# First head's sums behind seven mixing products instead of nine, with the general loop, the maxima and the transposed rows moved up

### Which function is being tuned?

```python
def gat_conv(x, src, dst, W, a_src, a_dst, b):          # 4 heads of 192, three layers, all on x1
    h = (x @ W).reshape(N, H, C)
    as_n = (h * a_src).sum(-1)
    ad_n = (h * a_dst).sum(-1)
    e = jax.nn.leaky_relu(as_n[src] + ad_n[dst], 0.2)
    m = jax.ops.segment_max(e, dst, num_segments=N)
    p = jnp.exp(e - m[dst])
    s = jax.ops.segment_sum(p, dst, num_segments=N)
    alpha = p / (s[dst] + 1e-16)
    return jax.ops.segment_sum(alpha[:, :, None] * h[src], dst, num_segments=N).reshape(N, H * C) + b
...
x1 = relu(xn @ W_ah + b_ah)
xs = [relu(gat_conv(x1, ...)) for each layer]
gnn = relu(concatenate(xs, axis=1) @ W_out + b_out)
...
# mix: 12 heads of 64 channels
q, k = l2_norm over nodes of (xn @ w_q), (xn @ w_k)
D_inv = 1 / (N + sum over nodes of q * k)
attn_matrix = q * k * D_inv
y = (v * k) * attn_matrix
mix = y @ w_proj + b_proj
```

### What was edited?

The step list is reordered: of the mixing products one stands ahead of the transpose `asT 1`, seven instead of nine stand ahead of the first head's sums, and two stand between the next heads; the transposes `mzT 1` and three steps around v, scores and av change places. The general loop is made by VectorE one chunk earlier, and the second chunk behind `trips`. The maxima of heads 0 and 1 begin in the last h products, tile by tile. ScalarE copies the transposed rows of `mzT` ahead of that step's softmax parts, and in two mixing steps it takes the weight splits later. GpSimd's transfers are reordered to fit. No arithmetic is added or removed.

```diff
                 (0, 1): lambda: (x_step("bounds", width=1, where=[4, 5]), x_step("xnT", 3, where=[2, 3])),
-                (0, 2): lambda: x_step("xnT", 4, where=[6, 7]), (0, 3): lambda: (x_step("trips", width=1, where=[4, 5]), use_banks(0, 1, 2, 3, 6, 7))}
+                (0, 3): lambda: (x_step("xnT", 4, where=[6, 7]), x_step("trips", width=1, where=[4, 5]), use_banks(0, 1, 2, 3, 6, 7))}
     use_banks(0, 1, 4, 5)
...
     x_step("countT", NT - 1)
-    x_step("asT", 1)
     fs = [("mix", f, part) for f in range(KC) for part in range(3)]
...
     agg = lambda j: mark("agg", j)
-    ft(6)
+    ft(1)
+    x_step("asT", 1)
+    ft(2)
     x_step("mzT", 0)
-    ft(3)
+    ft(4)
     agg(0)
...
     agg(1)
-    ft(1), gt(0, 0, 0), gt(0, 0, 1), gt(0, 0, 2)
+    ft(2), gt(0, 0, 0), gt(0, 0, 1), gt(0, 0, 2)
+    x_step("mzT", 1)
     agg(2)
-    x_step("mzT", 1)
     ft(1)
     agg(3)
-    ft(1), gt(0, 1, 0), gt(0, 1, 1), gt(0, 1, 2)
+    ft(2), gt(0, 1, 0), gt(0, 1, 1), gt(0, 1, 2)
     agg(4)
...
                 t_step("qk", u, g, t)
+    f_step("v", 0)
     x_step("scores")
     x_step("expert_biasT", width=1)
-    f_step("v", 0)
     f_step("v", 1)
     f_step("v", 2)
+    f_step("v", 3)
     x_step("wT")
-    f_step("v", 3)
-    for hp in range(4):
+    f_step("v", 4)
+    for hp in range(5):
         x_step("av", hp)
-    f_step("v", 4)
-    x_step("mT", 0)
-    x_step("av", 4)
-    x_step("mT", 1)
     f_step("v", 5)
-    x_step("mT", 2)
+    for t in range(3):
+        x_step("mT", t)
     x_step("av", 5)
...
 AGG_AT = [i for i, s in enumerate(STEPS) if s[1] == "agg"]
-FIRST_MIX = next(i for i, s in enumerate(STEPS) if s[1] == "mzT")
-
-
-MAX_AFTER = {("mix", 0, 0): (0,), ("mix", 0, 1): (1,), ("mix", 1, 0): (2,), ("mix", 1, 1): (3, 4),
-             ("mzT", 0): (5,), ("mix", 2, 2): (6,), ("mix", 3, 2): (7,),
-             ("wo", 0, 0, 1): (8,), ("wo", 0, 0, 3): (9,), ("agg", 5): (10,), ("wo", 0, 1, 2): (11,)}
+FIRST_SOFT = next(i for i, s in enumerate(STEPS) if s[4] == ("mix", 1, 2))
+
+
+MAX_AFTER = {("h", 2, 1, 0): ((0, 0, NT - 1),), ("h", 2, 1, 2): ((1, 0, NT - 1),), ("countT", NT - 1): ((0, NT - 1, NT), (1, NT - 1, NT)),
+             ("mix", 0, 1): ((2, 0, NT), (3, 0, NT)), ("mix", 1, 1): ((4, 0, NT),), ("mix", 1, 2): ((5, 0, NT),),
+             ("agg", 0): ((6, 0, NT),), ("agg", 1): ((7, 0, NT),), ("wo", 0, 0, 1): ((8, 0, NT),), ("wo", 0, 0, 3): ((9, 0, NT),),
+             ("agg", 5): ((10, 0, NT),), ("wo", 0, 1, 4): ((11, 0, NT),)}
+MAXED = [(j, d) for s in STEPS for j, d0, d1 in MAX_AFTER.get((s[1], *s[2]), ()) for d in range(d0, d1)]
+assert len(MAXED) == NHD * NT
 AS_HEADS = ((0, GH), (GH, NHD))
...
 SUMS_FIRST = {(4, 2): 7}
-MIXED_AT = {2: 3}
-MIX_AT = {1: 3, 4: 4, 10: 5}
-Y_AT = {1: 3, 6: 4}
+MIXED_AT = {3: 3}
+MIX_AT = {0: 2, 1: 3, 4: 4, 10: 5}
+Y_AT = {0: 2, 3: 3, 6: 4}
...
             ops[AGG_AT[j - 1]] += "a"
-        lo = AGG_AT[j - 1] + 1 if j else FIRST_MIX + 1
+        lo = AGG_AT[j - 1] + 1 if j else FIRST_SOFT
         between = range(lo, AGG_AT[j] + 1)[:-1] or range(AGG_AT[j], AGG_AT[j] + 1)
...
                 if j >= 2:
-                    pool.wait_ge(head_maxed, NT * (j - 1))
+                    pool.wait_ge(head_maxed, MAXED.index((j - 2, NT - 1)) + 1)
                 pool.dma_start(as_row[:, j % 2, :], as_scr[j:j + 1, :].to_broadcast([128, N])).then_inc(asrow_loaded[j % 2], 16)
...
-            store_as(1)
             for q in hs_stored:
...
             load_as_row(2)
-            mix_factors(0)
             load_as_row(3)
+            store_as(1)
             load_h(0)
             load_h(1)
-            store_y(0)
+            mix_factors(0)
             pool.wait_ge(row_stored, 32)
             load_as_row(4)
-            mix_factors(1)
-            load_as_row(5)
             store_mz(0)
...
             load_rows(1)
+            store_y(0)
+            load_as_row(5)
+            mix_factors(1)
             store_y(1)
...
             load_as_row(7)
-            mix_factors(2)
-            store_y(2)
             pool.wait_ge(hs_summed, 2 * NT * L)
...
             for si, (kind, name, args, n0, job) in enumerate(STEPS):
-                if si != FIRST_MIX + 1 and name != "gT":
+                late = (name, *args) in (("mix", 4, 1), ("mix", 5, 0))
+                if late:
+                    softmax_parts(SOFT[si][:-1])
+                elif name not in ("gT", "mzT"):
                     softmax_parts(SOFT[si])
-                if kind in "FTH":
+                if kind in "FTH" and not late:
...
                     free(act.activation(row_t[0:r, :], tsp(b, r), ACT.Copy), job)
+                    if name == "mzT":
+                        softmax_parts(SOFT[si])
                 elif name == "mix":
...
                         wait_freed(act, job)
+                        if late:
+                            softmax_parts(SOFT[si][-1:])
+                            pump(pump_at(kind, name, args, n0))
                         if args not in SQUARE_AT.values():
                             square_sum(part)
-                        if si == FIRST_MIX + 1:
-                            softmax_parts(SOFT[si])
                 elif name == "gT":
...
-            def head_max(j):
+            maxed = [0]
+
+            def head_max(j, d0, d1):
                 layer, h = divmod(j, GH)
-                dve.wait_ge(asrow_loaded[j % 2], 16 * (j // 2 + 1))
-                for d in range(NT):
-                    if NT * j + d >= 2:
-                        dve.wait_ge(head_maxed, NT * j + d - 1)
-                    dve.tensor_tensor_reduce(out=junk[:, (NT * j + d) % 2, :], in0=mask[:, d, :], in1=as_row[0:TT, j % 2, :], scale=1.0,
+                if d0 == 0:
+                    dve.wait_ge(asrow_loaded[j % 2], 16 * (j // 2 + 1))
+                if j < 2:
+                    dve.wait_ge(mask_ready, d1)
+                for d in range(d0, d1):
+                    n = maxed[0]
+                    maxed[0] += 1
+                    assert MAXED[n] == (j, d)
+                    if n >= 2:
+                        dve.wait_ge(head_maxed, n - 1)
+                    dve.tensor_tensor_reduce(out=junk[:, n % 2, :], in0=mask[:, d, :], in1=as_row[0:TT, j % 2, :], scale=1.0,
                                              scalar=NEG, op0=ALU.add, op1=ALU.max, accum_out=mx[:, d, h:h + 1]
...
                     dve.tensor_copy(trips_i[:, :], bsm[0:1, 5:6]).then_inc(trips_ready, 1)
+                    make_chunk(1)
                 elif name == "chunk":
...
                         trips = dve.value_load(trips_i[0:1, 0:1], min_val=1, max_val=UNITS)
-                    if c == CHUNKS - 1:
+                    if c == CHUNKS - 2:
...
                         make_chunk(0)
-                        make_chunk(1)
                 elif name == "ah":
...
                     relu_lo_part(f1_lo[:, k, 0:N], f1_hi[:, k, 0:N])
+                    if args == (L - 1, 1, 2):
+                        mixed_rows(KC - 1)
                 elif name == "h":
...
                             head_sums(SUMS_FIRST[f, part])
-                        if f not in MIXED_AT.values():
+                        if f not in MIXED_AT.values() and f < KC - 1:
                             mixed_rows(f)
                 elif name == "agg":
+                    if args[0] not in SUMS_FIRST.values():
+                        head_sums(args[0])
                     if args[0] in MIXED_AT:
                         mixed_rows(MIXED_AT[args[0]])
-                    if args[0] not in SUMS_FIRST.values():
-                        head_sums(args[0])
                 elif name == "wo":
...
                 if (name, *args) in MAX_AFTER:
-                    for j in MAX_AFTER[(name, *args)]:
-                        if j == 0:
-
-                            dve.wait_ge(mask_ready, NT)
-                            wait_filled(dve, ("countT", NT - 1))
-                        head_max(j)
+                    for j, d0, d1 in MAX_AFTER[(name, *args)]:
+                        head_max(j, d0, d1)
...
```

### Where does the old version spend its time?

One profiled execution on the slowest core, in us unless ns is written; L12 is line 12 of the kernel. 1 busy time (PEld: TensorE's weight loads), 2 busy tenths in 40 slices (PEclk: granted clock), 3 DMA queues, 4 the chain that ended last, 5 costly groups with the idle time before them and its releaser, 6 DMA issues.

```text
span 1231.4 us, 20269 instructions
## 1 busy us (share of the span) xinstructions
PE 1174.2 (95%) x7875; PEld 1144.5 (93%) x7875; DVE 735.4 (60%) x1490; ACT 553.8 (45%) x866; POOL 162.7 (13%) x236
## 2 busy tenths in 40 slices
PE   7898999899699999999999999999999999999997
PEld 7787899898698899999998999999999999999996
DVE  6887868877586746376332677523752465237743
ACT  5754534465736746122124258414741475137610
POOL 3022433431211201013001010100000000000000
PEclk9998999999899999999999999999999999999998
DMA  6433555552542523633224452222222222222211
GB/s 160 128 92 90 132 132 152 169 140 61 124 123 64 143 66 102 181 90 94 77 65 138 104 149 84 66 77 78 77 78 77 78 78 77 78 67 75 67 38 63
DMA packets 142982, 121.08 MB, mean 98 GB/s; under 512 B 12269, under 2 KB 133483, under 8 KB 142892
## 3 DMA queue, kind: packets, MB, share of 16 engines
q1 hardware_dynamic: 126108, 79.60, 22.8%
q0 software_dynamic: 15568, 37.94, 11.8%
q10 hardware_dynamic: 1216, 2.29, 0.6%
HBM read 106.74 MB, written 12.93 MB: 97 GB/s over the span
## 4 chain that ended last, share of the span: by engine, by line
PE 80%; DVE 7%; issue 5%; ACT 4%; DMA 2%; POOL 2%; DVEq 0%; SPq 0%; ACTq 0%; POOLq 0%
PE ps L957 51%; PE ps L968 20%; PE ps L1060 5%; PE ps L980 1%; PE ps L1103 1%; DVE w_lo L1602 1%; DVE junk L1679 1%; DVE prob L1660 1%; DMA rows<-mz_scr 1%; PE ps L1161 1%; ACT w_hi L1306 1%; DVE oh_s L1727 1%; DMA as_row<-as_scr 1%; DVE stats L1619 0%; ACT prob L1325 0%
## 5 line engine op out<-in xcount | busy, mean ns | idle before, releaser
L957 PE MATMUL ps<-f_hi,w_hi 128*128 128x314 f32 x1008 | 244.6, 312 | 5.8 <-DVE t_fm L1907 4.4
L957 PE MATMUL ps<-f_hi,w_lo 128*128 128x314 f32 x1008 | 240.6, 308 | 0.0
L957 PE MATMUL ps<-f_lo,w_hi 128*128 128x314 f32 x1008 | 240.6, 308 | 0.0
L1602 DVE TENSOR_TENSOR w_lo<-w_raw,w_hi 128x768 fp32r<-128x768 f32 x185 | 176.0, 976 | 32.5 <-ACT w_hi L1306 31.9
L968 PE MATMUL ps<-w_hi,f_hi 128*125 128x384 f32 x540 | 186.5, 345 | 1.2 <-DVE f_lo L1703 1.1
L968 PE MATMUL ps<-w_lo,f_hi 128*125 128x384 f32 x540 | 183.1, 339 | 0.0
L968 PE MATMUL ps<-w_hi,f_lo 128*125 128x384 f32 x540 | 182.9, 339 | 0.0
L957 PEld LDWEIGHTS ps<-f_hi,w_hi 128*128 128x128 f32 x1008 | 173.5, 191 | 8.3 <-DVE t_fm L1907 4.7
L957 PEld LDWEIGHTS ps<-f_lo,w_hi 128*128 128x128 f32 x1008 | 173.1, 191 | 0.0
L957 PEld LDWEIGHTS ps<-f_hi,w_lo 128*128 128x128 f32 x1008 | 172.3, 190 | 0.0
L1547 ACT ACTIVATE w_hi<-w_raw 128x768 fp32r<-128x768 f32 x90 | 73.4, 838 | 164.9 <-PE ps L957 164.9
(11 more groups left out here) (275 smaller groups left out, 1562.5 us busy)
## 6 DMA issues: line engine op xcount, KB each, us to landing
w_raw<-in_L_ffn_proj_w_dram SPq DMA_DIRECT2D x48, 384.0 KB, 3.4
w_raw<-in_L_ffn_fc_w_dram SPq DMA_DIRECT2D x47, 384.0 KB, 3.6
w_raw<-in_L_ffn_W_w_dram SPq DMA_DIRECT2D x24, 384.0 KB, 3.7
rows<-mz_scr POOLq DMA_DIRECT2D x24, 312.5 KB, 5.5
w_raw<-in_L_gnn_W_dram SPq DMA_DIRECT2D x18, 384.0 KB, 4.7
w_raw<-in_L_mix_w_qkv_dram SPq DMA_DIRECT2D x18, 384.0 KB, 5.0
w_raw<-in_L_gnn_W_out_dram SPq DMA_DIRECT2D x18, 384.0 KB, 4.4
h_scr<-h_st POOLq DMA_DIRECT2D x30, 188.5 KB, 5.4
```

The lines of the kernel that those rows point to most:

```text
L957: ins = pe.matmul(ps[:, b + o:b + o + HT], w, x[:, k, c0:c0 + HT], start=(k == 0 and i == 0), stop=(k == nk - 1 and i == 2))
L1602: return dve.tensor_tensor(w_lo[:, n_slot, :], w_raw[:, n_raw, :], w_hi[:, n_slot, :].bitcast(F32), ALU.subtract)
```

### How fast was the old version?

| | before |
|---|---|
| time, median of 3 runs (lowest to highest) | 1233.09 us (1233.07 to 1239.44) |
| the profiled execution's own time | 1233.26 us |
| its span | 1231.4 us |
| TensorE (PE) busy | 1174.2 us, 95% |
| VectorE (DVE) busy | 735.4 us, 60% |
| ScalarE (ACT) busy | 553.8 us, 45% |
| GpSimd (POOL) busy | 162.7 us, 13% |
| mean granted TensorE clock | 0.985 |
| moved by DMA | 121.08 MB, mean 98 GB/s |

### What did the forecast say?

TensorE, busy 95% of the span, was taken to bound the kernel, so order could recover only its idle time and clock. Terms: -8 -1 -4 -2 +3 = -12 us, giving 1221 us, range 1212 to 1231.

### Faster or slower?

Change in run time: -0.97%.

| | before | after |
|---|---|---|
| time, median | 1233.08 us (1232.52 to 1239.44) | 1222.41 us (1221.2 to 1223.98) |
| span of the profiled execution | 1231.4 us | 1222.2 us |
| TensorE busy | 1174.2 us | 1181.1 us |
| mean granted clock | 0.985 | 0.981 |

The ratio is 0.9903 (95% interval 0.9885 to 0.9921). On a second chip the same kernel gave 0.9895 (0.9875 to 0.9914).

The account below looks back on a forecast made before the run.

Parts of the forecast that it names:

- The general loop: Four TensorE waits for oh_d, 7.0 us; built one chunk earlier, VectorE later with the next one-hot rows: 4 us gained.
- The rows' trip through DRAM: Second layer's maxima, ahead of head 4: earlier transpose and row copy give over 11 us more lead, recovering 8 of 10 us.
- The maxima: 4.4 us wait for t_fm during maxima of heads 4 and 5: moving heads 0 and 1 into last h products gains 2 us.
- New waits: First head two products earlier, later heads with other fillers, VectorE nearly full there: new waits of some 3 us likely.
- the clock: Behind the stall for the second layer's rows, clock 0.73 over 5 us: a shorter gap gives back about 1 us.
- five causes: Said of TensorE's idle time where the change acts; the largest is a round trip through DRAM.
- The order around v, scores and av: The moved steps around v, scores and av: counted as nothing.
- The strongest way to slower: First head's rows late, ScalarE holds back weights and banks: 12.8 us trip exposed, about 1240 us; slower by over 0.5%: 0.08.

### Why the forecast of the time held and several of its steps did not

The measured time of the change is 1222.41 us against 1233.08, 10.7 us less; the forecast was 12 us less, 1221. Direction and size held, because misses of both signs nearly cancelled: the size is in good part luck.

**The main cause, in two parts.** The 10.7 us come from two groups of TensorE's waits that are gone, and would be more if the rest of the change did not take some back. First, VectorE makes the general loop one chunk earlier, and 7.0 us of TensorE's waits for its one-hot columns vanish. That edit alone on the kernel before took 1226.7 us against 1235.2 (ratio 0.9926), and undone alone in the changed kernel it cost 5.8 us. Second, the stall of 10 us behind the second layer's rows is gone (7.3 us for `g_tm`, 2.7 for `k_fm`; 1.0 for `k_fm` is left). The changed kernel covers it twice over, and with both covers taken away it took 1229.2 us against 1221.6, 7.7 us more. Against these gains stands what the rest of the change costs: the kernel before with only the early loop and the early rows took 1215.4 us, beside 1221.6 for the whole change on the same chip.

**The general loop, forecast at 4 of its 7.0 us.** The step said that VectorE would be later with the next one-hot rows and give part back. It gave nothing back: the last product of the loop came 7.6 us earlier with that edit alone (6.6 in the changed kernel). This term was undersized by 2 to 5 us (5.8 us when undone, 8.6 us alone).

**The rows' trip through DRAM, forecast at 8 of 10 us through the earlier transpose and copy.** The maxima of the second layer go to DRAM and back as rows before ScalarE can start the next head; the forecast had the stall behind this trip closed by starting it earlier. The stall did go. Early rows alone on the kernel before were worth 13.0 us (1222.3 us). But as the reason for the changed kernel's gain the step is wrong: with the transpose and the copy put back as late as before, the changed kernel took 1219.8 us, no slower, although ScalarE then idled 8.6 us for the rows. TensorE did not, because a second mixing product now stands between the fourth head's sums and the transposes that need ScalarE. With the products dealt as before and the rows late, the kernel took 1229.2 us and the wait for `g_tm` was back with 6.6 us, behind one product. Two remedies for one stall were in the change, and only the first was counted; the fillers, which are the mixing products between the heads, were booked as a cost alone.

**The maxima, forecast at 2 us for the 4.4 us wait for `t_fm`.** That wait fell to 0.8 us, but the first layer's transpose, which now stands behind three mixing products and not six, waits 4.3 us for `mz`, as the maxima of heads 2 and 3 and their sum-up end only at 201 us; VectorE itself had waited 3.3 us for the row of head 2 to be loaded. The third layer's transpose waits 3.0 us for `mz`, where before it waited 0.7 us for `relu_t`. By these waits the term gave nothing, or cost a few us; the maxima were not run alone.

**New waits, forecast at 3 us, and the clock, forecast as 1 us given back.** This is where the forecast was furthest off. The waits for `mz` and `relu_t` came to 14.2 us (0.7 us of it was there before), and the clock took instead of giving: in the profiled executions TensorE was busy 6.9 us longer with the same matmuls, and by the medians an estimated 3 to 5 us of the 16.1 us of idle time won were lost this way. On the other side the forecast had no term for short waits that went: 9.9 us of them stood in the kernel before beside those it counted (it spoke of five causes and named four), and 1.0 us was left. Around 268 us, waits of at most 2 us each left TensorE busy 3.24 of 6 us; the clock of the next 6 us, all busy, was 0.66, and a head's sums took 10.71 us where at full clock they take 8.34.

The Trainium skill ("TensorE: Matmul & The Clock Gate", "HAM oscillation — how this bites in real kernels") puts the price of slow time at that time times (1 - 1.2/2.4). Between the changed kernel and the one with only the early loop and the early rows the traces agree in size: clocks of 0.982 and 0.989 mean 44 and 27 us at half clock in spans of 1222.5 and 1212.6 us (twice the missing share times the span), so by that rule of the Trainium skill an estimated 8.7 us apart, and TensorE's busy times differ by 8.0. They agree less well where slow time falls into a stall: from the kernel before (0.985 in 1231.4 us) to the changed one (0.981 in 1222.2 us) the same estimate gives 4.8 us and TensorE's busy times differ by 6.9, and to the kernel with early rows alone (0.989 in 1219.7 us) it gives 5.1 us less and they differ by 1.0. In the kernel before, TensorE was busy only 1.33 of 4 us at clock 0.50 in its long stall.

**The order around v, scores and av, forecast at nothing.** It costs: the stage from the last k_tm to the global sums is 2.9 us longer after than before (89.7 for 86.8), and 87.3 us long with the old order put back. It is the clock, not idle time: TensorE is busy 84.6 us in it at clock 0.96 with the new order, and 82.1 us at 1.00 with the old. The kernel with the old order put back took 1219.3 us as a whole for 1221.6; the intervals of the two overlap.

What stays open: of the 6.2 us that the rest of the change costs, about 2.3 us are the order around v. In the traces the other losses against early loop and early rows alone lie over the first five heads (3.8 us), the other heads (1.5 us) and ahead of the heads (2.2 us); the last may be no effect at all, as the general loop ended at 159.7 and 159.4 us in two executions of the changed kernel and at 157.7 with only the later order around v put back. How they are divided between the new dealing of the products, the maxima and GpSimd's order was not tried; that the waits for `relu_t` and `mz` and the clock behind them make it up is read from the traces, not isolated. The products dealt as before with early rows were not run either.

The strongest way to slower that the forecast named, the first head's rows coming after ScalarE wants them, did not occur: the row was copied at 202.1 us, and ScalarE's first softmax instruction at 216.5 us waited for nothing.

### What carries over to other kernels?

A stall at the join of two engines can be closed from either side, by bringing the awaited data forward or by giving the waiting engine other work, and a change that does both earns it once; to price a part of a change, undo it in the changed kernel as well as doing it alone. When TensorE is busy for 95% of the span, count a reordering's new short waits together with the clock behind them: here 16.1 us less idle time gave only 9.2 us in the two profiled executions, and 10.7 to 13.3 by the medians. Look for the smallest subset of a reordering, since two one-step moves were worth 19.5 us here and the whole of it 10.7 to 13.3.

### What did the runs show of the hardware that was not expected?

Behind three waits of 0.7, 0.8 and 2.0 us, which ended at 264.0, 265.5 and 268.3 us, the clock fell: it was 0.77 from 264 to 270 us, with TensorE busy 3.24 of the 6 us, and 0.66 over the next six, all busy. Ahead of the global sums the same shows in several traces: with three waits for `m_tm` of at most 1.3 to 1.7 us the stage's clock was 0.96 in four and 0.98 in one of five traces; with one wait for `m_tm` of 1.7 to 2.2 us it was 1.00 in four and 0.98 in one of five. The order of the products differs between the two groups as well, so that the waits are not isolated.

What slow time costs depends on where it falls. One stall of 7.3 us with 2.7 us behind it, in the kernel before, had the clock at 0.50 over 4 us, of which TensorE was busy 1.33, and at 0.73 over the next 5 us, all busy: the slow time that fell into the stall cost nothing. So the mean clock is no measure of the loss: the changed kernel and the kernel before have the same range of mean clocks, 0.981 to 0.985, and the changed one has 16.1 us less idle time, yet TensorE is busy 6.9 us longer in the profiled execution of the changed one. With only the early loop and the early rows the mean clock was 0.989 in all four executions.
